# Windowed attention in an eight-core AdaLN block: scores and values per head on 64x32 tiles of TensorE instead of per head pair with zero blocks, square sums by VectorE, and a new order of the work

## The chip, the cores and the metric

One Trainium2 chip, all eight of its cores, one program. The metric is device microseconds of the slowest core, from the median of several runs. Everything is float32 (the projections in the fp32r format, as a high and a low part), except the mask, which is bfloat16.

## What is computed

A layer norm with modulation, a quaternion attention over 2048 tokens, then another modulated norm and six layers of windowed attention with a gated feed-forward. The part around the change is one layer's attention (heads of 64, windows of 32 tokens that look at themselves and the window before):

```python
q, k, v = split(x @ Wqkv)              # 16 heads x 64
q = l2norm(q) * qs;  k = l2norm(k) * ksc
q = q * cos * scale + rotate_half(q) * sin * scale
k = k * cos / scale + rotate_half(k) * sin / scale
sim = einsum('bhwie,bhwje->bhwij', bq, bk2) * 8   # 32 queries, 64 keys of two windows
attn = softmax(where(mask, -max, sim))
out = einsum('bhwij,bhwje->bhwie', attn, bv2) @ Wo
x = out + x;  x = ffn(shift_tokens(x)) + x
```

## The kernel before

Each core takes 512 tokens that end at its own part of the sequence, as four tiles of 128 tokens. The layers run over `TILES`, a list of (layer, tile) pairs: four tiles in the first layer and three in each of the other five, so G = 19 steps. All that a step needs of the layer below is the output of the tile three places earlier in this list (`needs`), and so the steps are one software pipeline: while the feed-forward of step g runs, the attention of g + 1 and the projections of g + 2 run beside it.

Each engine has its instructions in an order written out by hand: a loop over g at the end of its block, with helper calls for g, g + 1, g + 2 and so on (POOL, ACT, PE and DVE each have one). Every helper waits on semaphores for what it reads and for the bank or buffer that it writes. An engine takes its instructions strictly in that order.

One step goes through these helpers. `round_x` and `rest_of_x` (DVE, L1397, L1403) split x into a high and a low part. `project` (PE, L937) makes six blocks of 512 columns, each from three matmuls: q in blocks 0 and 1 (banks 0, 1), k in blocks 2 and 3 (the same banks, so they wait for `rotate`), v in blocks 4 and 5. `square` (ACT, L624) writes the squares of q and k to `sq`; `rotate` (DVE, L1431) multiplies a block of q or k by its tables, after its square; `evac_v` (ACT, L629) takes v out. `fold_squares` (POOL, L421) adds the two halves of each head's squares, `square_sums` (DVE, L1440) reduces the folded half to 32 sums, `guard_sums` (L1446) bounds them, and `inv_norms` (L1191 to L1198) is an inverse root in eight small chained instructions. `add_halves` and `unit` (POOL, L409, L428) finish q and k. PE transposes them (L952, a helper that the transposes of q, k, p and o share), ACT takes them to `qT` and `kT` (`evac_q` L659, `evac_k` L670). `kT` has two copies of the 128 partitions: copy 0 holds the first head of a pair in partitions 0 to 63 and zeros below, copy 1 the second head in 64 to 127 and zeros above. So one matmul over 128 partitions gives both heads of a pair, 128 columns wide, and `vf` is built in the same way for the values. `carry_k` (L654) moves the last window of keys to the front, scaled, for the next tile.

`scores` (PE, L1005) does 4 head pairs x 4 windows per call, each to a 32-partition slice of a bank, added on a mask that `mask_scores` (L994) wrote. Then `row_max` (DVE, L1461), `shift_by_max` (L1467), `probabilities` (ACT, L682), `row_sums` and `inv_sums` (DVE, L1471, L1475), the transposes of p, `evac_p` (ACT, L687), `values` (PE, L1050), `output` (DVE, L1481), the transposes of o, `evac_o` (ACT, L692), `project_o` (PE, L1070), `add_x` (DVE, L1493). The feed-forward is `ffn_centre` (PE, L1078), `ffn_scale` and `ffn_square` (ACT, L701, L696), `ffn_variance` (PE, L1083), `ffn_variances` (DVE, L1517), `ffn_inv_deviation` and `ffn_diagonal` (POOL, L452, L457), `ffn_spread` (PE, L1088), `ffn_normalise` (DVE, L1522), `ffn_gates` (PE, L1109), `ffn_gelu` (ACT, L708), `ffn_gated` (DVE, L1532), `ffn_out` (PE, L1118), `ffn_add_x` (DVE, L1542). `load_table` (ACT, L676) changes between the tables of Exp and Gelu, twice a step. Beside this, `weights` splits the next layer's weights (ACT L597, POOL L392), `table_half` makes its rotary tables (POOL, L398), and SyncE moves v through DRAM (`move_v`) to give each window its frame of 64 tokens. At step `AFTER` = 4, a shorter computation (`light_...`) gives the keys that come ahead of the first tile of layer 1.

## Time and profile before

| | us |
|---|---|
| median of the runs shown (460.38, 462.01, 500.7) | 462.01 |
| the profiled execution: its own time | 460.53 |
| its span, on the slowest core (core 2) | 458.0 |
| spans of the eight cores | 454.4 to 458.0 |

The profile is of one execution. The span goes from the first to the last instruction of a core; 2.5 us of the execution's own time lie around it. PE is TensorE's matmul, PEld its weight load, DVE is VectorE, ACT is ScalarE, POOL is GpSimd. A float32 matmul shows as two records of PE and two of PEld, a transpose as one of each.

### The profile page before, as it was taken

The page shows a single profiled execution, that of the slowest core. Times are in us where ns is not written, and L with a number is a line of the kernel's source. Part 1 is how long each engine was busy: PE and PEld are TensorE (multiplying, and loading weights), DVE is VectorE, ACT ScalarE, POOL GpSimd, SP SyncE. Part 2 cuts the span into 40 slices and gives each one's busy share as a digit, 9 for nine tenths or more (in the row PEclk, how much of TensorE's full clock was granted, in tenths as well). Part 3 has the DMA queues.
Part 4 walks back from the last instruction along what each step waited for, and adds up shares of the span by engine and source line. Part 5 has one row for each costly group of instructions (what it writes and reads, how often), then busy time and mean ns, then how long its engine had stood idle before and what let it go on. Part 6 is the DMA issues. An engine that isn't in the chain of part 4 may idle for free.

```text
span 458.0 us, 11570 instructions; the slowest of 8 cores (454.4 to 458.0 us)
## 1 busy us (share of the span) xinstructions
PE 401.0 (88%) x4372; PEld 326.0 (71%) x4391; DVE 341.4 (75%) x769; ACT 319.4 (70%) x574; POOL 323.1 (71%) x255
## 2 busy tenths in 40 slices
PE   2967679799989989999999999999999999998774
PEld 2645468587677768777787787877878778786663
DVE  4797794768788757878879788797886888867432
ACT  2661123668697858779787787887878978678642
POOL 6599373786969966696976969769688696567100
PEclk9967575999999989999999999999999999999887
DMA  7952614141534435452465533635336235142200
GB/s 185 264 208 63 219 60 80 44 96 50 136 92 95 119 79 146 180 140 81 107 154 172 139 99 102 185 133 134 114 113 172 93 69 139 48 94 89 52 0 17
DMA packets 24245, 52.22 MB, mean 114 GB/s; under 512 B 2784, under 2 KB 7072, under 8 KB 24192
## 3 DMA queue, kind: packets, MB, share of 16 engines
q1 hardware_dynamic: 24192, 51.50, 40.6%
q8 instruction: 35, 0.57, 0.5%
q14 instruction: 18, 0.15, 0.1%
HBM read 41.07 MB, written 10.42 MB: 112 GB/s over the span
## 4 chain that ended last, share of the span: by engine, by line
PE 73%; ACT 10%; DVE 8%; issue 3%; POOL 2%; DMA 2%; SPq 1%; POOLq 0%; DVEq 0%; ACTq 0%
PE ps L937 16%; PE ps L952 15%; PE ps L1005 9%; PE ps L1050 8%; PE ps L1070 8%; PE ps L1109 6%; ACT pr L682 4%; PE ps L1118 3%; ACT vs L629 2%; PE ps L1078 2%; DMA tr<-in_x 2%; PE ps L994 1%; PE ps L1083 1%; ACT tr L545 1%; ACT kT L670 1%
## 5 line engine op out<-in xcount | busy, mean ns | idle before, releaser
L1431 DVE TENSOR_TENSOR tr<-ps,tabl 128x1024 f32<-128x1024 f32 x76 | 91.3, 1222 | 38.8 <-ACT sq L624 38.8
L428 POOL TENSOR_TENSOR u<-u,rn 128x1024 f32<-128x1024 f32 x38 | 71.6, 1906 | 64.4 <-DVE rn L1198 64.4
L409 POOL TENSOR_TENSOR u<-tr 128x512 f32<-128x512 f32 x76 | 96.1, 1279 | 12.4 <-DVE tr L1431 12.4
L624 ACT ACTIVATE sq<-ps 128x512 f32<-128x512 f32 x76 | 45.4, 599 | 46.8 <-PE ps L937 44.8
L937 PE MATMUL ps<-whi,xs 128*128 128x512 f32 x228 | 73.3, 403 | 0.0
L937 PE MATMUL ps<-wlo,xs 128*128 128x512 f32 x114 | 53.5, 469 | 1.6 <-DVE xs L1403 1.5
L937 PEld LDWEIGHTS ps<-whi,xs 128*128 128x128 f32 x228 | 44.7, 196 | 7.2
L676 ACT ACT_TABLE_LOAD x38 | 48.8, 1283 | 0.7
L421 POOL TENSOR_TENSOR sq<-sq 128x1024 f32<-128x1024 f32 x19 | 45.1, 2372 | 2.6 <-ACT sq L624 2.6
L670 ACT ACTIVATE kT<-ps 64x512 f32<-64x512 f32 x76 | 44.8, 589 | 2.2 <-PE ps L952 0.8
L1005 PE MATMUL ps<-kT,qT 128*32 128x128 f32 x1216 | 42.3, 281 | 2.9 <-ACT kT L647 1.7
L1050 PE MATMUL ps<-vf,pT 128*32 128x128 f32 x1216 | 41.9, 279 | 2.1 <-ACT pT L687 1.9
L1070 PE MATMUL ps<-od,wo 128*128 128x128 f32 x304 | 42.3, 282 | 0.7 <-ACT od L692 0.7
L392 POOL TENSOR_TENSOR wlo<-wraw,whi 128x1024 fp32r<-128x1024 f32 x18 | 42.6, 2374 | 0.0
L952 PE MATMUL ps<-cst,u 128*128 128x128 f32 x304 | 40.5, 277 | 1.4 <-POOL u L428 1.4
L952 PEld LDWEIGHTS ps<-cst,u 128*128 128x128 f32 x304 | 35.7, 143 | 7.8 <-POOL u L428 3.7
L1070 PEld LDWEIGHTS ps<-od,wo 128*128 128x128 f32 x304 | 36.8, 191 | 4.8 <-issue 3.8
L952 PE MATMUL ps<-cst,pr 128*128 128x128 f32 x152 | 25.6, 293 | 15.3 <-ACT pr L682 15.3
L1005 PEld LDWEIGHTS ps<-kT,qT 128*32 128x32 f32 x1216 | 31.9, 112 | 9.1 <-ACT kT L670 4.9
L1050 PEld LDWEIGHTS ps<-vf,pT 128*32 128x32 f32 x1216 | 31.4, 111 | 9.7 <-ACT pT L687 6.1
L1461 DVE TENSOR_REDUCE mx<-ps 128x8 f32<-128x512 f32 x38 | 26.1, 687 | 11.5 <-PE ps L1005 11.5
L952 PEld LDWEIGHTS ps<-cst,pr 128*128 128x128 f32 x152 | 16.5, 144 | 23.1 <-ACT pr L682 19.2
(202 smaller groups left out, 824.7 us busy)
## 6 DMA issues: line engine op xcount, KB each, us to landing
vf<-v_scratch SPq DMA_DIRECT2D x76, 256.0 KB, 5.4
v_scratch<-vs SPq DMA_DIRECT2D x19, 512.0 KB, 2.7
wraw<-in_wqkv SPq DMA_DIRECT2D x18, 512.0 KB, 7.3
wo<-in_wo SPq DMA_DIRECT2D x6, 512.0 KB, 8.7
w<-in_w SPq DMA_DIRECT2D x6, 341.0 KB, 9.3
w<-in_w SPq DMA_DIRECT2D x6, 192.0 KB, 8.6
od<-in_w SPq DMA_DIRECT2D x3, 341.0 KB, 3.7
tr<-in_x SPq DMA_DIRECT2D x3, 256.0 KB, 7.6
```

The lines of the kernel that those rows point to most:

```text
L409: pool.tensor_tensor(uh[:, j, :, :, lo], th[:, j, :, 0, :, lo], th[:, j, :, 1, :, hi], ALU.add).then_inc(added, 1)
L421: pool.tensor_tensor(sh[:, :, 0, :], sh[:, :, 0, :], sh[:, :, 1, :], ALU.add).then_inc(folded, 1)
L428: pool.tensor_tensor(x, x, rn[:, g % 2, j * H:(j + 1) * H].unsqueeze(2).broadcast_to([P, H, DH]), ALU.mult).then_inc((q_normed, k_normed)[ ...
L624: act.activation(sq[:, c * 512:c * 512 + 512], ps[:, QK_BANK[c], :], ACT.Square).then_inc(squared, 1)
L670: act.activation(kT[r, a, 4 * b:4 * b + 4, W:W + P], bank(T_BANK[b])[r], ACT.Copy).then_inc(k_evac, 1)
L676: act.activation(table_out[:, int(function == ACT.Exp), g:g + 1], table_in[:, :], function)
L937: mm = pe.matmul(ps[:, (QK_BANK + V_BANK)[c], :], xs[:, g % 2, x, :], w[TILES[g][0] % 2][:, cols], start=(i == 0), stop=(i == 2))
L952: mm = pe.transpose(ps[:, bk, j * P:j * P + P], src[:, (4 * b + j) * P:(4 * b + j + 1) * P], ident)
L1005: mm = pe.matmul(ps[W * w:W * w + W, S_BANK[b], j * P:j * P + P], qT[:, hp, W * w:W * w + W], kT[:, :, hp, W * w:W * w + 2 * W], start=Fal ...
L1050: mm = pe.matmul(ps[W * w:W * w + W, O_BANK[b], j * P:j * P + P], pT[:, hp, W * w:W * w + W], vf[:, :, w, hp * DH:hp * DH + DH], start=Tru ...
L1070: mm = pe.matmul(ps[:, Y_BANK, Y_COL:Y_COL + P], wo[L % 2][:, k, :], oT[:, k, :], start=(k == 0), stop=(k == HP - 1))
L1431: v.tensor_tensor(tr[:, c, :, :].rearrange("p s (h d) -> p s h d", d=DH), q, cs, ALU.mult).then_inc(rotated, 1)
```

## The change

`kT` and `vf` lose their second copy and the zeros. A score matmul now takes one head: 64 partitions, 32 queries, 64 keys. The two heads of a pair (a = 0 and 1) lie in different halves of the partitions and go to different PSUM banks. The values are done in the same way, and v's columns and Wo's rows are reordered on the host to fit. Both calls of `row_max` and of `output` now wait for both calls of `scores` or `values`, as each bank is written by both. `evac_k` copies all 128 partitions at once (two calls a step in place of four), and `carry_k` copies half as many elements. The fold on POOL goes: `square_sums` becomes two reductions on DVE over full heads, one for q and one for k. The four orders of the instructions are new.

```diff
-        vf = sb("vf", [P, 2, NW, HP * DH])
+        vf = sb("vf", [P, NW, HP * DH])
-        kT = sb("kT", [P, 2, HP, W + P])
+        kT = sb("kT", [P, HP, W + P])
...
-            def fold_squares(g):
-
-                sh = sq[:, :].rearrange("p (h s d) -> p h s d", s=2, d=DH // 2)
-                pool.wait_ge(squared, 4 * g + 4)
-                pool.tensor_tensor(sh[:, :, 0, :], sh[:, :, 0, :], sh[:, :, 1, :], ALU.add).then_inc(folded, 1)
-
...
-                r = slice(DH * a, DH * a + DH)
-                act.activation(kT[r, a, 4 * b:4 * b + 4, W:W + P], bank(T_BANK[b])[r], ACT.Copy).then_inc(k_evac, 1)
-                if g == AFTER and (b, a) == (1, 1):
+                act.activation(kT[:, 4 * b:4 * b + 4, W:W + P], bank(T_BANK[b]), ACT.Copy).then_inc(k_evac, 1)
+                if g == AFTER and b == 1:
...
-                for j in range(4):
-                    hp = 4 * b + j
+                for hp in range(4 * n, 4 * n + 4):
                     for w in range(NW):
-                        mm = pe.matmul(ps[W * w:W * w + W, S_BANK[b], j * P:j * P + P], qT[:, hp, W * w:W * w + W],
-                                       kT[:, :, hp, W * w:W * w + 2 * W], start=False, stop=True, skip_group_check=True)
+                        for a in range(2):
+                            r = slice(DH * a, DH * a + DH)
+                            mm = pe.matmul(ps[W * w:W * w + W, S_BANK[a], hp * 2 * W:(hp + 1) * 2 * W], qT[r, hp, W * w:W * w + W],
+                                           kT[r, hp, W * w:W * w + 2 * W], start=False, stop=True, skip_group_check=True)
                 mm.then_inc(scored, 1)
...
                     for w in range(NW):
-                        mm = pe.matmul(ps[W * w:W * w + W, O_BANK[b], j * P:j * P + P], pT[:, hp, W * w:W * w + W],
-                                       vf[:, :, w, hp * DH:hp * DH + DH], start=True, stop=True)
+                        for a in range(2):
+                            r = slice(DH * a, DH * a + DH)
+                            mm = pe.matmul(ps[W * w:W * w + W, O_BANK[a], j * DH:(j + 1) * DH], pT[r, j, W * w:W * w + W],
+                                           vf[r, w, j * DH:(j + 1) * DH], start=True, stop=True)
                 mm.then_inc(av_done, 1)
...
+            def square_sums(g, j):
+
+                v.wait_ge(squared, 4 * g + 2 * j + 2)
+                v.tensor_reduce(ss[:, j * H:(j + 1) * H], sq[:, j * INNER:(j + 1) * INNER].rearrange("p (h d) -> p h d", d=DH), AX, ALU.add).then_inc(sq_summed, 1)
+
```

The new orders, from the loops of the four engines (all steps live; one name stands for one call, in order):

- POOL, body g: unit(g, 1), weights(g+3), add_halves(g+1, 0, 0), ffn_inv_deviation(g-1), ffn_diagonal(g-1), add_halves(g+1, 0, 1), table_half(g+3), add_halves(g+1, 1, 0), add_halves(g+1, 1, 1), unit(g+1, 0).
- ACT, body g: evac_p(g, 0), ffn_gelu(g-1, 0), ffn_gelu(g-1, 1), evac_p(g, 1), ffn_gelu(g-1, 2), load_table(Exp), evac_o(g, 0), carry_k(g+1), evac_o(g, 1), weights(g+4), square(g+2, 0), square(g+2, 1), evac_q(g+1, 0), evac_q(g+1, 1), square(g+2, 2), evac_k(g+1, 0), evac_k(g+1, 1), ffn_scale(g), ffn_square(g), evac_v(g+2, 0), square(g+2, 3), evac_v(g+2, 1), probabilities(g+1), load_table(Gelu).
- PE, body g: project_o(g, 0), project(g+2, 0), project(g+2, 1), project_o(g, 1), transpose_q(g+1, both), project(g+2, 2), transpose_k(g+1, both), ffn_centre(g), scores(g+1, 0), scores(g+1, 1), ffn_variance(g), project(g+2, 4), project(g+2, 3), project(g+2, 5), ffn_spread(g), ffn_gates(g, 1), ffn_gates(g, 0), transpose_p(g+1, both), values(g+1, 0), values(g+1, 1), ffn_out(g), mask_scores(g+2), transpose_o(g+1, both).
- DVE, body g: inv_norms(g+1, 0 to 2), output(g, 0), inv_norms(g+1, 3), output(g, 1), inv_norms(g+1, 4), ffn_add_x(g-1), inv_norms(g+1, 5), round_x(g+2), inv_norms(g+1, 6), rest_of_x(g+2), inv_norms(g+1, 7), rotate(g+2, 0), add_x(g), rotate(g+2, 1), square_sums(g+2, 0), rotate(g+2, 2), row_max(g+1, 0), ffn_variances(g), row_max(g+1, 1), shift_by_max(g+1), ffn_normalise(g), rotate(g+2, 3), row_sums(g+1), square_sums(g+2, 1), inv_sums(g+1), ffn_gated(g, 0), ffn_gated(g, 1), guard_sums(g+2), ffn_gated(g, 2).

## Rows read from the trace of the kernel before

**Rows 1.** The page: busy time of each engine, and the chain by engine

```profile
PE 401.0 (88%) x4372; PEld 326.0 (71%) x4391; DVE 341.4 (75%) x769; ACT 319.4 (70%) x574; POOL 323.1 (71%) x255
...
PE 73%; ACT 10%; DVE 8%; issue 3%; POOL 2%; DMA 2%; SPq 1%; POOLq 0%; DVEq 0%; ACTq 0%
```

**Rows 2.** Busy time in stretches: PE, PEld, DVE, ACT, POOL, then granted clock

```profile
160.00:179.00 19.00, 16.68 (x200) 13.72 (x201) 12.50 (x31) 13.28 (x25) 11.90 (x10) 0.91 0.33 94
...
255.00:274.00 19.00, 18.04 (x220) 14.66 (x220) 15.28 (x33) 15.68 (x29) 15.44 (x13) 1.00 0.40 110
```

**Rows 3.** Timeline of DVE: start, us, line, operation

```profile
242.03 1.23 DVE L1467 TENSOR_TENSOR pr<-ps,mx 128x1024 f32<-128x1024 f32 x1
...
253.13 2.37 DVE L1431 TENSOR_TENSOR tr<-ps,tabl 128x1024 f32<-128x1024 f32 x2 [1.07 <-ACT sq L624]
256.04 1.23 DVE L1431 TENSOR_TENSOR tr<-ps,tabl 128x1024 f32<-128x1024 f32 x1 [0.53 <-ACT sq L624]
...
258.34 0.69 DVE L1461 TENSOR_REDUCE mx<-ps 128x8 f32<-128x512 f32 x1 [0.47 <-PE ps L1005]
260.05 0.16 DVE L1517 TENSOR_SCALAR fvar<-ps 128x1 f32<-128x1 f32 x1 [1.02 <-PE ps L1083]
...
260.85 1.22 DVE L1467 TENSOR_TENSOR pr<-ps,mx 128x1024 f32<-128x1024 f32 x1
...
263.32 1.21 DVE L1471 TENSOR_REDUCE rs<-pr 128x16 f32<-128x1024 f32 x1
264.56 0.25 DVE L1475 RECIPROCAL ri<-rs 128x16 f32<-128x16 f32 x1
264.73 1.16 DVE L1440 TENSOR_REDUCE ss<-sq 128x32 f32<-128x1024 f32 x1
...
269.69 0.29 DVE L1403 TENSOR_TENSOR xs<-xT,xs 128x128 fp32r<-128x128 f32 x1
```

**Rows 4.** Timeline of PE: start, us, line, operation

```profile
244.40 0.66 PE L952 MATMUL ps<-cst,pr 128*128 128x128 f32 x4 [0.79 <-ACT pr L682]
244.89 1.49 PE L1109 MATMUL ps<-fxn,w 128*128 128x128 f32 x12
...
250.62 1.16 PE L1070 MATMUL ps<-od,wo 128*128 128x128 f32 x8
251.53 0.47 PE L937 MATMUL ps<-wlo,xs 128*128 128x512 f32 x1
...
257.19 1.08 PE L1005 MATMUL ps<-kT,qT 128*32 128x128 f32 x32
258.20 0.49 PE L1078 MATMUL ps<-xa,cst 128*128 128x128 f32 x2
```

**Rows 5.** Timeline of PE, only 257.22 to 257.32: records under way then

```profile
257.19 0.32 PE L1005 MATMUL ps<-kT,qT 128*32 128x128 f32 x4
```

**Rows 6.** Groups of instructions: mean time of one record by shape

```profile
L1005 PE MATMUL ps<-kT,qT 128*32 128x128 f32 x1216 | 42.3, 281 | 2.9 <-ACT kT L647 1.7 <-ACT kT L670 1.1
L1070 PEld LDWEIGHTS ps<-od,wo 128*128 128x128 f32 x304 | 36.8, 191 | 4.8 <-issue 3.8 <-ACT od L692 0.9
L1005 PEld LDWEIGHTS ps<-kT,qT 128*32 128x32 f32 x1216 | 31.9, 112 | 9.1 <-ACT kT L670 4.9 <-issue 2.1
...
L898 PE MATMUL ps<-wraw,xT 128*32 128x512 f32 x8 | 1.1, 605 | 0.0
```

**Rows 7.** Timeline of ACT, around the copies of the keys

```profile
252.50 0.60 ACT L624 ACTIVATE sq<-ps 128x512 f32<-128x512 f32 x1
...
255.93 2.44 ACT L670 ACTIVATE kT<-ps 64x512 f32<-64x512 f32 x4
```

**Rows 8.** The fold on POOL, among the groups of 255 to 274

```profile
L421 POOL TENSOR_TENSOR sq<-sq 128x1024 f32<-128x1024 f32 x1 | 2.4, 2367 | 0.0
```

**Rows 9.** Timeline of PE in the last step

```profile
430.54 0.49 PE L1088 MATMUL ps<-fdiag,cst 128*128 128x128 f32 x2 [1.61 <-POOL fdiag L457]
432.13 1.11 PE L952 MATMUL ps<-cst,pr 128*128 128x128 f32 x4 [1.10 <-ACT pr L682]
433.04 2.77 PE L1109 MATMUL ps<-fxn,w 128*128 128x128 f32 x12
...
442.87 1.16 PE L1070 MATMUL ps<-od,wo 128*128 128x128 f32 x8 [0.69 <-ACT od L692]
```

**Rows 10.** All `shift_by_max` of the span: duration min/median/max, first and last start

```profile
L1467 DVE TENSOR_TENSOR pr<-ps,mx x19: 1224/1225/1227, 85.3 to 429.8; 128x1024 f32<-128x1024 f32 x19
```

More of the change, by code:

```diff
@@ L644, in light_keys @@
                 act.wait_ge(scored, 2 * AFTER)
-                for a in range(2):
-                    r = slice(DH * a, DH * a + DH)
-                    act.activation(kT[r, a, :, 0:W].rearrange("p (c j) n -> p c j n", c=2), ps[r, A_BANK, 0:4 * LW].rearrange("p (j c n) -> p c j n", c=2, n=W), ACT.Copy,
-                                   scale=cst[r, C_KS:C_KS + 1]).then_inc(l_k_evac, 1)
+                act.activation(kT[:, :, 0:W].rearrange("p (c j) n -> p c j n", c=2), ps[:, A_BANK, 0:4 * LW].rearrange("p (j c n) -> p c j n", c=2, n=W), ACT.Copy,
+                               scale=cst[:, C_KS:C_KS + 1]).then_inc(l_k_evac, 1)
             def carry_k(g):
@@ L653, in carry_k @@
                 after(act, scored, 2 * g)
[L654 removed]
+                act.activation(kT[:, :, 0:W], kT[:, :, P:P + W], ACT.Copy, scale=cst[:, C_KS:C_KS + 1]).then_inc(k_carried, 1)
             def evac_q(g, b):
@@ L715, in _ @@
             act.wait_ge(in_prm, 16)
-            for g in range(-5, G):
-                if live(g + 2):
+            for g in range(-4, G + 1):
+                if live(g):
+                    evac_p(g, 0)
+                if live(g - 1):
+                    ffn_gelu(g - 1, 0)
+                    ffn_gelu(g - 1, 1)
+                if live(g):
+                    evac_p(g, 1)
+                if live(g - 1):
+                    ffn_gelu(g - 1, 2)
+                if live(g):
+                    load_table(ACT.Exp, g)
+                    evac_o(g, 0)
+                if live(g + 1):
+                    carry_k(g + 1)
+                if live(g):
+                    evac_o(g, 1)
+                if live(g + 4):
+                    weights(g + 4)
+                if live(g + 2):
+                    square(g + 2, 0)
+                    square(g + 2, 1)
+                if live(g + 1):
+                    evac_q(g + 1, 0)
+                    evac_q(g + 1, 1)
+                if live(g + 2):
+                    square(g + 2, 2)
+                if live(g + 1):
+                    evac_k(g + 1, 0)
+                    evac_k(g + 1, 1)
+                if live(g):
+                    ffn_scale(g)
+                    ffn_square(g)
+                if live(g + 2):
+                    evac_v(g + 2, 0)
                     square(g + 2, 3)
-                    evac_v(g + 2, 0)
+                    evac_v(g + 2, 1)
                 if live(g + 1):
@@ L1128, in _ @@
             pe.wait_ge(cleared, 7)
-            for g in range(-3, G):
+            for g in range(-2, G):
                 if live(g):
-                    transpose_o(g, 1)
+                    project_o(g, 0)
                 if live(g + 2):
+                    project(g + 2, 0)
                     project(g + 2, 1)
+                if live(g):
+                    project_o(g, 1)
                 if live(g + 1):
@@ L1575, in _ @@
                 if live(g + 1):
-                    inv_norms(g + 1, 2)
                     inv_norms(g + 1, 3)
+                if live(g):
+                    output(g, 1)
+                if live(g + 1):
                     inv_norms(g + 1, 4)
@@ L1605, in _ @@
                     shift_by_max(g + 1)
+                if live(g):
+                    ffn_normalise(g)
                 if live(g + 2):
                     rotate(g + 2, 3)
-                if live(g):
-                    ffn_normalise(g)
                 if live(g + 1):
                     row_sums(g + 1)
+                if live(g + 2):
+                    square_sums(g + 2, 1)
+                if live(g + 1):
+                    inv_sums(g + 1)
+                if live(g):
+                    ffn_gated(g, 0)
+                    ffn_gated(g, 1)
+                if live(g + 2):
+                    guard_sums(g + 2)
+                if live(g):
+                    ffn_gated(g, 2)
             for j in range(OUT_TILES):
```

180 lines of the change are left out of this document (52 added, 128 removed).

## The prediction

> **What bounds the kernel now.** I read the page first: PE is busy 88% of the span and carries 73% of the chain that ended last [rows 1]. A share over the whole span mixes stages, so the busy time of one steady stretch comes next: in 255 to 274 PE is busy 18.04 of 19.00 us, while DVE, ACT and POOL have 15.3 to 15.7, and the granted clock is 1.00, which is the 2.4 GHz level [rows 2]. The period of a step is read from the timeline of DVE, from one `shift_by_max` to the next: 260.85 - 242.03 = 18.8 us [rows 3]. PE's busy time scaled to a period is 18.04 x 18.8 / 19 = 17.9 us; its one regular wait is 0.8 us, for the exponentials, ahead of the transposes of p [rows 4]. So a step is a full PE queue plus one stall. The other engines wait for PE or for what PE feeds: DVE's four waits in a period are 1.07, 0.53, 0.47 and 1.02 us [rows 3]. The rest of the span is a start of 85.3 us ahead of the first step's `shift_by_max` and an end of 458.0 - 429.8 = 28 us behind the last one [rows 10]. The 18 periods between them take 344.5 us, 6 more than 18 x 18.8: two steps are longer, those in which the light keys are made.
>
> **Scores and values on 64x32 tiles (PE).** One call of `scores` is 16 matmuls, shown as 32 records, and takes 258.20 - 257.19 = 1.01 us until the next instruction starts [rows 4]. That is 32 ns a record, while the full-width records of `project_o` take (251.53 - 250.62) / 8 = 114 ns each [rows 4]. The four windows lie on four column tiles and run at once: 0.03 us after the first start four records are under way [rows 5]. So a call is 8 waves of 4 records, 126 ns a wave, ends included. What a wave costs by width comes from two rows of the same tile shape: 605 ns for 512 columns, 281 ns for 128 [rows 6], so 0.84 ns a column, 54 ns for 64 columns and 108 ns for 128. The new call has 32 matmuls, 64 records, of 64 columns. No row shows two tiles in different halves of the partitions. If they run beside each other as the column tiles do, it is 8 waves of 8 records, about 55 ns each: 0.45 us. If only four records run at once, it is 16 waves of 55 ns: 0.9 us, nearly what it is. If something else sets the pace it can be far more; the nearest price is the weight load. A load of 128 columns shows 191 ns, one of 32 columns 112 [rows 6], so 0.82 ns a column and 26 ns for 32; were all 64 loads in series, a call would take 1.7 us. I take 0.45 us, by the nearest row: four records that start within 0.03 us in [rows 5] show that neither issue nor weight loads hold tiles apart by 26 ns. Four calls a step: from 4.04 to 1.8 us, PE's work falls from 17.9 to about 15.7 us a period. The bounds of the four calls are 1.8 and 7 us.
>
> Four records that all start between 257.19 and 257.22 are 10 ns apart or less [rows 5]. The Trainium skill, TensorE: Matmul & The Clock Gate, "Wait — 56ns, not 53.3ns?", says that the distance from start to start never falls under about 25 ns, however few the columns. By that rule a new call would be 64 x 25 ns = 1.6 us, an estimate from the page, and PE would get slower. The average of 32 ns a record in [rows 4] would still obey it; those first four records do not.
>
> **Keys (ACT).** Four copies of 64 partitions took 2.44 us [rows 7]; two of 128 are about 1.2, as a 128x512 activation takes 0.60 [rows 7]. `carry_k` halves. ACT gains some 1.5 us a period, and `scores` can start one or two copies earlier. ACT is not the bound, so this pays only as slack and at the start, where the copies of the first keys lie on the chain.
>
> **Square sums (POOL to DVE).** POOL loses 2.4 us a step [rows 8]. It is not on the path in the middle of the span, so that is worth nothing by itself. DVE has one reduction of 1.16 us now, and two over 1024 elements later; the same shape is `row_sums`, 1.21 us [rows 3]. So +2 x 1.21 - 1.16 = +1.26 us of DVE in each step. This is the price of the change, and it decides what is late next.
>
> **The new bound.** In one period DVE works 18.82 - (1.07 + 0.53 + 0.47 + 1.02) = 15.7 us, of which about 0.2 is an edge instruction that not every step has: 15.5. Add 1.26, and take off about 0.3 for the waits that close, since an instruction that does not wait starts some 0.08 us before the one ahead of it ends. That is 16.4 us, more than PE's 15.7. I went through the new DVE order by hand with the durations of the rows. It is dense, with one gap that no order can hide: `rest_of_x` ends, block 0 is projected (0.06 us to start, then 252.50 - 251.53 = 0.97 until its square starts, [rows 4, 7]), squared (0.60, [rows 7]), and only then `rotate` starts. From the end of `rest_of_x` that is about 1.7 us, of which `inv_norms` 7 fills 0.2. So a period of 16.4 + 1.5 = 17.9 us. The other engines fit beside it, though with small slack: the second call of `scores` ends about 0.1 us before `row_max` wants it; the exponentials about 0.1 us before `row_sums`; the first gelu 0.3 us before `ffn_gated`; `project_o` 0 ends just as x is ready for `project` 0. PE's 15.7 us leave it 2.2 us idle a period, in gaps under 0.6 us by this timetable: behind the transposes of p (both heads' values wait for ACT's copies, which have gelus between them), ahead of the transposes of o, and ahead of the gates. The stall for the exponentials goes, because `ffn_gates` stands ahead of the transposes of p. As `row_max` and `output` wait for both calls, DVE's next items behind them wait too (`shift_by_max`, then `ffn_normalise` and `rotate` 3), which the short calls cover. DMAs: the frames of v are stored and loaded in the same number and size, and queued behind the same semaphores; SyncE's queue has the same items.
>
> **The sum.** Each period is 18.8 - 17.9 = 0.9 us shorter. From the first shift to the last there are 18 periods, 85.3 to 429.8 us. 18 x 0.9 = 16.2 us. The light keys need one copy in place of two and stand behind two key copies in place of four, three copies of 2.44 / 4 = 0.6 us less [rows 7]; of these 1.8 us I count 1, as the rest of that step's extra work stays. At the start the two saved copies are 0.8 us. At the end, PE ran the gates at half rate (12 records in 2.77 us against 1.49, [rows 4, 9]), so records shown there cost double; `project_o` 1 ended 13 us after the last shift [rows 9, 10], and with both value calls side by side and the feed-forward's output behind them I count about 2 us less. Together 20 us: 460.5 - 20 = 440.5 us for the profiled execution, which is 1.5 us under the median shown. I keep 440.
>
> **The rivals.**
> *Two rows of tiles do not overlap.* A call is 0.9 us: PE has 17.5 us of work, and the second `scores` ends 0.8 us later, 0.7 of it past the slack. The period is about 18.5, 18 x 0.6 = 11 us more: 451 us. For it: no row shows the overlap. Against it: the two heads share neither partitions nor banks. The Trainium skill, TensorEngine Tiling (Array Packing), "Gotcha 1: PSUM Pressure", says that row tiles cannot use one PSUM bank at the same time; no run here shows it yet.
> *Each record has a fixed cost, of weight load or of issue.* This is the one that ends slower: at 1.7 us a call PE has 13.9 + 4 x 1.7 = 20.7 us and is the bound again; (20.7 - 18.8) x 18 = 34 us more than before, less 3 of the other gains: 492 us. It decides from 13.9 + 4h = 18.8, h = 1.2 us a call, 19 ns a record. The 25 ns of the page cited above would land here too: (13.9 + 6.4 - 18.8) x 18 - 3 = 24 us over before, 485, an estimate; of this rival's chance it has less than half, as [rows 5] speak against it.
> *The clock falls.* PE has more idle time. Behind 1.61 and 1.10 us of idle the gates took 2.77 us for 1.49, so half rate [rows 9]; and the stretch 160 to 179, with a stall for the keys, had a clock of 0.91 [rows 2]. Were gates and transposes of p at half rate in every step, that is 1.3 + 0.5 us, 0.3 of it covered: a period of 19.4 and 467 us. Against it: 0.79 us of idle in each step does not do it now [rows 2, 4].
> *The tight places slip.* Half a microsecond a step lost in waits that the hand-made timetable has at zero: 449 us.
>
> **How the numbers follow.** The forecast has 0.58 (434 to 446), the tight places 0.12, no overlap of rows 0.12, the clock 0.09, the fixed cost 0.09. The range reaches down to 431, for a period of 17.4 us (DVE 16.0 plus 1.4), and up to 458, which takes in both cases near 450. A measurement can tell 2%, so 452.8 and 471.3 are the bounds: faster 0.76, within 2% 0.15, slower 0.09.
>
> **What would show it.** A steady period of 17.9 us; a `scores` call of about 0.45 us with up to eight records under way; DVE busy about 16.4 us of a period with one wait of about 1.4 us, ahead of the first `rotate`; L952's wait for the exponentials gone; PE at about 15.7 us. I am wrong if the calls take 0.9 us or more, if the granted clock in the middle is under 1.00, or if DVE has several waits of half a microsecond.

## The result, and the profile after

The changed kernel takes 479.49 us (median of 4 executions, 478.64 to 483.56) against 461.19 us for the kernel before beside it. The ratio is 1.0445, with a 95% interval of 1.03 to 1.0591: it is slower, and the forecast of 440.0 (431 to 458) was wrong. The profiled execution took 478.64 us. The ratio leaves out one execution of the kernel before (500.7 us) and two of the changed kernel in which one die was slower at a lower clock, though some cores had a low clock in all four of the latter.

The page of the kernel after, its slowest core: busy time, the queue that carries instructions (transfers, MB, share), and the chain by engine.

```profile
PE 405.2 (85%) x6823; PEld 340.2 (71%) x6823; DVE 355.7 (75%) x788; ACT 289.4 (61%) x534; POOL 276.0 (58%) x235
...
q8 instruction: 55, 0.90, 0.8%
...
PE 58%; ACT 17%; issue 11%; DVE 7%; POOL 3%; DMA 3%; SPq 1%; POOLq 0%; DVEq 0%; ACTq 0%
```

Against [rows 1], PE's share of the chain fell from 73% to 58%, and "issue", time in which an engine waited for nothing that the profile shows, rose from 3% to 11%. The instruction queue made 35 transfers before and 55 now. The cores of this execution differ, which those of before hardly did (454.4 to 458.0):

```profile
core 1: 476.9 us, clock 0.862
core 2: 461.3 us, clock 0.946
core 3: 453.0 us, clock 0.934
...
core 6: 474.5 us, clock 0.871
```

Busy time in stretches of core 3, then of core 1 (PE, PEld, DVE, ACT, POOL, granted clock, DMA share, GB/s), which answer to [rows 2]:

```profile
160.00:179.00 19.00, 17.68 (x355) 15.18 (x354) 16.59 (x35) 14.16 (x26) 12.95 (x10) 1.00 0.57 170
...
333.00:352.00 19.00, 17.68 (x354) 15.11 (x353) 16.66 (x36) 14.90 (x28) 13.56 (x12) 1.00 0.51 143
```

```profile
160.00:179.00 19.00, 17.96 (x341) 15.24 (x340) 14.30 (x31) 14.07 (x26) 11.35 (x10) 0.81 0.51 123
...
255.00:274.00 19.00, 18.28 (x345) 16.14 (x346) 15.74 (x34) 13.65 (x26) 12.03 (x11) 0.81 0.43 113
```

So two things have to be kept apart. Cores 0, 1, 6 and 7 had a granted clock of 0.81, neither of the two levels 1.00 (2.4 GHz) and 0.50 (1.2 GHz), over some 155 us; they end last. Core 3 never had it, and still spans 453.0 us, where the forecast has 438.

On core 3, a step that nothing disturbs is what the prediction drew. Its timeline of DVE, which answers to [rows 3]:

```profile
333.35 1.22 DVE L1438 TENSOR_TENSOR pr<-ps,mx 128x1024 f32<-128x1024 f32 x1
...
337.16 1.21 DVE L1413 TENSOR_REDUCE ss<-sq 128x16 f32<-128x1024 f32 x1
...
344.85 1.23 DVE L1403 TENSOR_TENSOR tr<-ps,tabl 128x1024 f32<-128x1024 f32 x1 [1.79 <-ACT sq L616]
...
348.01 1.21 DVE L1413 TENSOR_REDUCE ss<-sq 128x16 f32<-128x1024 f32 x1
...
351.64 1.22 DVE L1438 TENSOR_TENSOR pr<-ps,mx 128x1024 f32<-128x1024 f32 x1
```

The period is 351.64 - 333.35 = 18.29 us, with the one wait ahead of the first `rotate`, 1.79 us (forecast 17.9, with 1.4 to 1.5). DVE is busy 16.66 of 19.00 us there, 16.0 a period (forecast 16.4); PE 17.68, which is 17.0 a period, where the forecast has 15.7. PE in the same step, which answers to [rows 4], and then the records under way from 348.50 to 348.60 only, which answer to [rows 5]:

```profile
336.45 1.04 PE L935 MATMUL ps<-cst,pr 128*128 128x128 f32 x8
338.04 1.86 PE L1026 MATMUL ps<-vf,pT 64*32 64x64 f32 x128 [0.56 <-ACT pT L675]
...
348.50 1.51 PE L989 MATMUL ps<-kT,qT 64*32 64x64 f32 x128
349.94 0.38 PE L1059 MATMUL ps<-cst,fsq 128*128 128x1 f32 x2
```

```profile
348.50 0.31 PE L989 MATMUL ps<-kT,qT 64*32 64x64 f32 x11
```

The wait for the exponentials ahead of the transposes of p (now L935) is gone, as forecast. Both calls of `scores` take 349.94 - 348.50 = 1.44 us, 0.72 a call (forecast 0.45, before 1.01). That is 11 ns a record on average: eleven start in 0.1 us. Eight at once in waves of 55 ns would need one each 7 ns. Such waves do occur: every eighth record starts at 348.505, .585, .641, .697, .772, .920, .986 us, so 56 ns apart where it runs freely, with longer steps of up to 148 ns between. What makes these steps longer is open. The two calls of `values` take 339.83 - 338.04 = 1.79 us, in which PE waits 0.36 us for the second copy of p.

What the forecast hadn't is a pause within the calls. PE of core 3, at two places, then busy time and clock behind the first:

```profile
289.11 1.51 PE L989 MATMUL ps<-kT,qT 64*32 64x64 f32 x128
290.54 0.27 PE L1059 MATMUL ps<-cst,fsq 128*128 128x1 f32 x1
293.62 0.27 PE L1059 MATMUL ps<-cst,fsq 128*128 128x1 f32 x1 [2.81 <-issue]
...
366.66 1.29 PE L989 MATMUL ps<-kT,qT 64*32 64x64 f32 x103
368.80 0.43 PE L989 MATMUL ps<-kT,qT 64*32 64x64 f32 x25 [0.86 <-issue]
```

```profile
293.60:297.50 3.90, 3.88 (x12) 3.14 (x12) 1.98 (x3) 1.20 (x2) 3.10 (x4) 0.59 0.00 0
```

Between two records of one call (`ffn_variance`, right behind the scores), with no wait for a semaphore, PE stops for 2.81 us and goes on partly at the 1.2 GHz level (clock 0.59). I numbered all of TensorE's instructions in the trace (records of PE and PEld, and waits for semaphores) and put the packets of the instruction queue beside them. The longest six pauses of core 3, each from the start of the record before to the start of the next, some 0.2 us more than the idle time in the profile:

```
resumed at  pause   line   number of instruction   mod 256   16 KB transfer before it
129.77      1.31    L1026  2491                    187       127.5 to 128.4
197.51      1.18    L1059  5051                    187       195.2 to 196.2
205.74      0.91    L1026  5307                    187       203.1 to 204.3
272.06      1.37    L989   7867                    187       269.4 to 270.5
293.62      3.07    L1059  8635                    187       291.2 to 292.3
368.80      1.07    L989   11451                   187       366.5 to 367.5
```

Every pause stands at the same place of a block of 256 instructions, and a block is one transfer of 16 KB: 64 bytes an instruction. (On two of the eight cores the trace lacks 19 of TensorE's records, and there the number drifts down from 187 to 169.) Each time a transfer has landed 1.3 to 1.6 us ahead. In general a transfer leaves once the border before it is passed, on this core up to 7 us behind it. In two of the six pauses (197.51 and 293.62) the block before was the pair of score calls alone and used up in 1.4 to 1.5 us; in the others it held one dense pair, lasted 4 to 7 us, and the transfer left 3 to 6 us late. In the kernel before, core 3, a block lasts 9 to 14 us; transfers leave up to 9.3 us late there too, and PE never has to wait for one.

What goes with a late transfer shows in the same traces, though no experiment changed it. On the six cores whose records are complete, 73 transfers of the changed kernel left over 3.5 us behind the border. Meanwhile the DMA engines were over 60% busy in 29 of the 73, and in 34 they were under 30% busy but a pause had just ended; where they were that quiet and no pause came before, none of 148 was as late. Two late ones, from the border to the start of the transfer, the first of the kernel with its borders at the ends (below), the second of the changed kernel, both on core 3 (the last two numbers are the DMA share and GB/s):

```profile
171.87:178.71 6.84, 6.59 (x47) 5.79 (x47) 4.08 (x14) 4.40 (x8) 4.54 (x3) 1.00 0.97 225
```

```profile
197.51:203.09 5.58, 5.13 (x32) 4.22 (x31) 4.85 (x7) 4.26 (x7) 4.48 (x6) 1.00 0.24 97
```

### The profile page after: what moved, and what is told of

It is laid out like the page before. It is cut to its first block, busy times and chain, and to the rows that moved or that the text cites. A ratio compares the mean times of both kernels' runs of the same rounds, so it can differ in the third digit from the quotient of the medians.

```text
span 476.9 us, 16430 instructions; the slowest of 8 cores (453.0 to 476.9 us)
## 1 busy us (share of the span) xinstructions
PE 405.2 (85%) x6823; PEld 340.2 (71%) x6823; DVE 355.7 (75%) x788; ACT 289.4 (61%) x534; POOL 276.0 (58%) x235
## 4 chain that ended last, share of the span: by engine, by line
PE 58%; ACT 17%; issue 11%; DVE 7%; POOL 3%; DMA 3%; SPq 1%; POOLq 0%; DVEq 0%; ACTq 0%
PE ps L920 18%; PE ps L935 8%; PE ps L1046 8%; PE ps L989 6%; ACT L664 4%; PE ps L1026 4%; PE ps L1094 4%; ACT pr L670 3%; DMA row<-in_row 3%; ACT pT L675 2%; PE ps L977 2%; ACT od L680 2%; ACT fg L696 2%; PE ps L1085 2%; PE ps L1059 1%
## 5 line engine op out<-in xcount | busy, mean ns | idle before, releaser
L920 PE MATMUL ps<-whi,xs 128*128 128x512 f32 x228 | 78.4, 428 | 0.0
L621 ACT ACTIVATE vs<-ps 128x512 f32<-128x512 f32 x38 | 22.7, 598 | 54.9 <-PE ps L920 54.2
L1046 PEld LDWEIGHTS ps<-od,wo 128*128 128x128 f32 x304 | 41.0, 205 | 9.1 <-ACT od L680 7.7
L1413 DVE TENSOR_REDUCE ss<-sq 128x16 f32<-128x1024 f32 x38 | 45.9, 1208 | 0.0
L1026 PE MATMUL ps<-vf,pT 64*32 64x64 f32 x2432 | 35.3, 236 | 12.3 <-ACT pT L675 7.0
L935 PE MATMUL ps<-cst,u 128*128 128x128 f32 x304 | 42.3, 286 | 1.2 <-POOL u L422 1.2
L1026 PEld LDWEIGHTS ps<-vf,pT 64*32 64x32 f32 x2432 | 28.0, 111 | 21.1 <-ACT pT L675 16.8
L1085 PE MATMUL ps<-fxn,w 128*128 128x128 f32 (+1 forms) x228 | 35.1, 312 | 7.5 <-DVE fxn L1493 6.9
L446 POOL TENSOR_TENSOR frs<-fvar,exponent 128x1 f32<-128x1 f32 x19 | 10.8, 568 | 52.5 <-DVE fvar L1488 52.5
L935 PEld LDWEIGHTS ps<-cst,u 128*128 128x128 f32 x304 | 37.3, 147 | 4.7 <-POOL u L422 2.1
L680 ACT ACTIVATE od<-ps 128x512 f32<-128x512 f32 x38 | 22.5, 593 | 29.0 <-PE ps L935 28.9
L1085 PEld LDWEIGHTS ps<-fxn,w 128*128 128x128 f32 (+1 forms) x228 | 30.4, 203 | 11.6 <-DVE fxn L1493 11.6
L1432 DVE TENSOR_REDUCE mx<-ps 128x8 f32<-128x512 f32 x38 | 25.7, 684 | 16.5 <-PE ps L989 16.4
```

Source lines behind the costliest of these rows:

```text
L920: mm = pe.matmul(ps[:, (QK_BANK + V_BANK)[c], :], xs[:, g % 2, x, :], w[TILES[g][0] % 2][:, cols], start=(i == 0), stop=(i == 2))
L935: mm = pe.transpose(ps[:, bk, j * P:j * P + P], src[:, (4 * b + j) * P:(4 * b + j + 1) * P], ident)
L1026: mm = pe.matmul(ps[W * w:W * w + W, O_BANK[a], j * DH:(j + 1) * DH], pT[r, j, W * w:W * w + W], vf[r, w, j * DH:(j + 1) * DH], start=True ...
L1046: mm = pe.matmul(ps[:, Y_BANK, Y_COL:Y_COL + P], wo[L % 2][:, k, :], oT[:, k, :], start=(k == 0), stop=(k == HP - 1))
L1085: mm = pe.matmul(ps[0:KT[k], bank, k * P:k * P + P], w1[L % 2][:, first + P * k:first + P * k + KT[k]], fxn[:, :], start=True, stop=True)
L1413: v.tensor_reduce(ss[:, j * H:(j + 1) * H], sq[:, j * INNER:(j + 1) * INNER].rearrange("p (h d) -> p h d", d=DH), AX, ALU.add).then_inc(sq ...
```

## The experiments

Theory S, supply: PE starves at borders of instruction blocks that fall around a pair of dense calls. Theory O: the new order (or the sums on DVE) is what brings 0.81 on. The kernels ran in five sessions, each on one chip beside the kernel before; sessions 1 and 3 had the same chip. One table for all; the kernel before takes 459.9 to 460.7 us in each. "Pauses" are the idle times of PE over 0.3 us that the profile puts down to "issue", from 80 to 430 us, the mean of the eight cores of the profile; on the six cores that can be numbered, all but 11 of 706 stand at a border. "Undisturbed" is the mean span of all cores of all executions with a mean clock of 0.90 or over; the last column counts the others. The median is over all executions, so it holds those others too; kernels are compared by the ratio or by "undisturbed". The ratio is blank where too few executions could be compared.

| kernel | session | PE instr. a step | median us | ratio (95%) | pauses us | undisturbed us | cores under 0.90 |
|---|---|---|---|---|---|---|---|
| before | all | 461 | 460.4 | 1 | 0 | 456.4 | 14 of 288 |
| changed, the result above | | 717 | 479.49 | 1.0445 (1.03 to 1.0591) | 12.7 | 458.7 | 20 of 32 |
| changed, again | 1 | 717 | 484.43 | | 13.5 | 458.6 | 22 of 32 |
| new order and sums, old tiles | 1 | 461 | 503.81 | | 0 | 471.9 | 40 of 48 |
| changed, one head of a pair at a time | 1 | 717 | 492.18 | 1.0589 (1.0504 to 1.0674) | 11.3 | 468.5 | 38 of 48 |
| before, each matmul as two | 1 | 717 | 489.14 | 1.0627 (1.0588 to 1.0665) | 15.0 | 480.7 | 0 of 32 |
| changed, fold on POOL | 2 | 717 | 486.76 | 1.0533 (1.0471 to 1.0595) | 12.7 | 472.1 | 30 of 40 |
| before, small tiles for scores | 2 | 589 | 483.24 | 1.0514 (1.0434 to 1.0593) | 19.8 | 476.1 | 0 of 32 |
| changed, old tiles for values | 2 | 589 | 482.38 | | 6.7 | 452.3 | 34 of 48 |
| before, sums on DVE | 2 | 461 | 463.14 | 1.0049 (1.0013 to 1.0086) | 0 | 458.2 | 4 of 40 |
| changed, borders inside the calls | 3 | 768 | 453.74 | 0.9863 (0.9838 to 0.9889) | 5.9 | 445.9 | 0 of 32 |
| the same, borders at the ends | 3 | 768 | 479.95 | 1.0315 (1.027 to 1.0359) | 20.1 | 467.0 | 4 of 32 |
| before, small scores, borders inside | 3 | 640 | 476.07 | 1.0362 (1.0311 to 1.0412) | 8.3 | 466.4 | 0 of 32 |
| changed, zero weights | 3 | 717 | 466.87 | 1.0162 (1.0134 to 1.019) | 12.4 | 458.1 | 0 of 32 |
| changed, a third time | 4 | 717 | 468.74 | 1.0172 (1.0131 to 1.0213) | 13.5 | 460.0 | 0 of 32 |
| borders inside, moved by ten | 4 | 768 | 450.78 | 0.9792 (0.9741 to 0.9843) | 4.1 | 444.4 | 0 of 32 |
| new order, old tiles, zero weights | 4 | 461 | 476.96 | 1.0361 (1.0334 to 1.0388) | 0 | 471.8 | 0 of 32 |
| new order and sums, old tiles, again | 5 | 461 | 503.22 | | 0 | 473.3 | 19 of 40 |
| the same, zero weights, again | 5 | 461 | 476.48 | 1.0335 (1.0309 to 1.0361) | 0 | 471.6 | 0 of 32 |
| borders inside, moved by ten, again | 5 | 768 | 470.56 | 1.0192 (1.017 to 1.0215) | 5.1 | 444.6 | 28 of 48 |

**The first four.** The changed kernel again:

> The changed kernel once more, to see how often its cores run with the granted clock at 0.81 for a long stretch. Theory A (the change brings this clock): in each run some cores have a mean granted clock under 0.88 and a span over 470 us, while the kernel before has none in most runs; time about 479 us. Rival B (chance of that one profile): most runs have all cores over 0.92 and 453 to 461 us of span, time about 460 us.

The new orders and sums with the old tiles (`kT`, `vf`, `evac_k`, `scores`, `values` as before):

> The new orders and the square sums on VectorE stay; scores and values go back to 128x32 tiles with zero blocks (two key copies, two frames of v, the old order of heads). Theory A (the small tiles bring the pauses inside the calls and the clock of 0.81): no pause over 0.3 us inside a call of scores or values, mean clock of every core over 0.92, PE has about 18 us of work a period, so a period of about 18.9 us and 462 us in all, plus or minus 5. Rival C (the new orders are to blame): 475 us or more, with the low clock again.

The changed kernel with the head loop outermost, so that neighbours in the stream share a half of the partitions:

```diff
-                for hp in range(4 * n, 4 * n + 4):
-                    for w in range(NW):
-                        for a in range(2):
+                for a in range(2):
+                    for hp in range(4 * n, 4 * n + 4):
+                        for w in range(NW):
```

> The changed kernel with the loop over the two heads of a pair outermost in both calls: the same number of instructions, but neighbours in the queue share the upper or the lower half of the partitions. If eight tiles at once draw the clock down to 0.81, that goes (all cores over 0.92) and a call takes 0.9 us in place of 0.7: about 462 us. If the number of instructions is to blame, the pauses inside the calls stay as in the changed kernel (4 to 10 us a core) and the clock too.

The kernel before with each matmul of scores and values cut in two of 64 columns (same tiles, same work, twice the instructions):

```diff
-                        mm = pe.matmul(ps[W * w:W * w + W, S_BANK[b], j * P:j * P + P], qT[:, hp, W * w:W * w + W],
-                                       kT[:, :, hp, W * w:W * w + 2 * W], start=False, stop=True, skip_group_check=True)
+                        for a in range(2):
+                            mm = pe.matmul(ps[W * w:W * w + W, S_BANK[b], j * P + 2 * W * a:j * P + 2 * W * a + 2 * W], qT[:, hp, W * w:W * w + W],
+                                           kT[:, a, hp, W * w:W * w + 2 * W], start=False, stop=True, skip_group_check=True)
...
```

> The kernel before, with each matmul of scores and values done as two of 64 columns: same tiles, same order, same columns streamed, twice the instructions in these calls. Theory F (the engine's instructions arrive too slowly for dense calls): pauses of 0.3 us or more appear inside the calls that the kernel before has not, 3 to 10 us in sum, and the time rises by as much, to about 467 us. Without theory F: no pauses and at most 2 us more, 461 to 463 us. The clock stays as before if only the width of the tiles lowers it.

With the old tiles the new order is slower than with the small ones, undisturbed by 471.9 - 458.6 = 13 us, and it has the stretches at 0.81: theory A, that the small tiles bring them, fell. Eight tiles at once are not the reason either: with one head of a pair at a time, where a pair of score calls takes 1.7 us, the stretches stay (38 of 48). The kernel before, cut in two, has no such stretch, and loses 29 us, 15.0 of them in pauses. One of its pauses, core 5:

```profile
188.19 0.65 PE L1006 MATMUL ps<-kT,qT 128*32 128x64 f32 x24 [3.88 <-issue]
```

**The next four**, each with one part of the change alone or undone. The fold back on POOL, in the new order:

> The changed kernel with one thing undone: the sums of squares go back to one fold on GpSimd (some 2.5 us, free there) and one reduction of 1.16 us on VectorE in place of two of 1.21. Theory D (VectorE sets the period of an undisturbed step of the changed kernel, 18.3 us on core 3): the period of undisturbed steps falls by the 1.26 us to about 17.1 to 17.4 us, where TensorE would bound it; the pauses inside TensorE's calls stay (10 to 15 us a core), and the time is about 12 us under that of the changed kernel, 467. Rival T (TensorE sets it, with its waits): the period stays at 18.1 to 18.3 and the time at 477 to 484. On the clock: if the order alone brings the stretches at 0.81, they stay in nearly every execution; if the two reductions did (through the order in which VectorE lets TensorE go), they are gone and the time is 445 to 455.

Old order, small tiles for the scores only:

> The kernel before, in its own order, with its fold on GpSimd, and only the scores on 64x32 tiles (64 matmuls of 64 columns a call in place of 16 of 128; keys kept once, so two evacuations of keys in place of four on ScalarE); the values stay as they were. Theory S (the pauses come from the number of instructions that TensorE must be supplied with, and have a threshold): the extra instructions are half those of the changed kernel, 1.5 a matmul of before in place of 2; few pauses (under 5 us a core), clock as before (0.93 to 0.95), scores 0.72 us a call in place of 1.01, TensorE 0.6 us less a step, time 450 to 458. Rival (every long run of small matmuls starves, whatever the total): two calls of 64 records apart from each other still pause, 10 us or more a core, and the time is 465 to 490, as with every matmul split in two (489).

New order, old tiles for the values only:

> The changed kernel (new order, sums on VectorE) with the values back on 128x32 tiles, two frames with zero halves, 16 matmuls a call; the scores stay on 64x32 tiles. Half of the added instructions are gone. Theory S (supply of instructions with a threshold): pauses fall from about 12 us a core to under 5, the half clock behind them goes too; the undisturbed period rises by at most 0.5 us (values 0.3 us a call dearer on TensorE), and where no stretch at 0.81 falls the span is 450 to 455; the stretches at 0.81 stay, so the median is 470 to 478. Rival (pauses come from the 128 records of the two score calls in a row alone): pauses stay at 10 us or more, and the time at 480 or over.

Old order and old tiles, the two sums on DVE:

> The kernel before, in its own order and with its own tiles, with the sums of squares on VectorE (two reductions of 1.21 us in place of one of 1.16, no fold on GpSimd). Theory D and the rows of before (TensorE sets its period of 18.8 us, VectorE is busy 15.1 us of it): the added 1.26 us lie in VectorE's idle time only if no chain runs through them; I expect 0 to 0.6 us a step, 461 to 471, and a clock as before, 0.93 to 0.95, with no stretch at 0.81. Rival (the sums on VectorE are what costs, in any order): 1.26 us a step in full, 480 or over, as the new order with the old tiles had it (19.75 us a step).

The sums on DVE cost nothing that matters in the old order (ratio 1.0049). In the new order, giving them back made the period longer, 19.0 us at the least in place of 18.3: theory D as I put it failed. The timeline of DVE of that kernel, core 1, shows that one wait became three (the step shown took 19.9 us; in others the first wait is 0.8 us):

```profile
343.50 0.69 DVE L1440 TENSOR_REDUCE mx<-ps 128x8 f32<-128x512 f32 x1 [1.70 <-PE ps L997]
...
349.21 1.22 DVE L1421 TENSOR_REDUCE ss<-sq 128x32 f32<-128x1024 f32 x1 [0.41 <-POOL sq L421]
...
357.34 1.23 DVE L1411 TENSOR_TENSOR tr<-ps,tabl 128x1024 f32<-128x1024 f32 x1 [1.63 <-ACT sq L624]
```

The supply shows where only the scores have small tiles: 64 records a call, two calls apart, and still PE stops for 3.9 us within the second and goes on slowly (a projection record of 0.77 us where [rows 4] has 0.47). Core 4:

```profile
284.76 0.83 PE L1000 MATMUL ps<-kT,qT 64*32 64x64 f32 x60
...
285.94 0.66 PE L1000 MATMUL ps<-kT,qT 64*32 64x64 f32 x40
290.32 0.65 PE L1000 MATMUL ps<-kT,qT 64*32 64x64 f32 x24 [3.72 <-issue]
...
291.35 0.77 PE L931 MATMUL ps<-wlo,xs 128*128 128x512 f32 x1
```

I had expected few pauses, under 5 us, from half the instructions. In the new order they were 6.7 us, in the old one 19.8: the count of instructions isn't what decides. Where the borders fall seems to: here too the pauses inside the calls stand at number 187 of 256.

**Moving the borders.** Small matmuls of no use are put ahead of the values and of their waits for p and for the frames of v, into banks that the values overwrite:

```diff
+FILL = [43, 32, 16, 26, 20, 26, 26, 25, 26, 25, 26, 25, 26, 25, 26, 25, 26, 25, 0]
...
+                    for i in range(FILL[g]):
+                        w, a = i // 2 % NW, i % 2
+                        r = slice(DH * a, DH * a + DH)
+                        pe.matmul(ps[W * w:W * w + W, O_BANK[a], 0:W], identb[r, 0:W], maskb[r, 0, 0, 0:W], start=True, stop=True)
```

> The changed kernel with 16 to 43 small bf16 matmuls more a step on TensorE (32 columns each, on 64x32 tiles, ahead of the values, into a bank that the values then overwrite), so that a step holds 768 of TensorE's instructions, three blocks of 16 KB at 64 bytes each, in place of 717, and the borders of blocks fall inside the two dense pairs of calls in every step (66 instructions behind the start of the values, 191 behind that of the scores). Theory S (the pauses are TensorE waiting for its next block of instructions where the block before it was used up in 1.4 us, since in all traces every pause stands at the same place of a block, instruction 187 of 256): no step has a block used in under 4.5 us, so the pauses fall from about 12 us a core to under 3, the half clock behind them goes, and cores without a stretch at 0.81 span 441 to 447. With stretches at 0.81 the median is 460 to 470. Rival (it is the total of instructions that costs, or the dense calls themselves): 1,000 instructions more give more pauses, 12 us a core or over, and a median of 480 to 490.

With 73 in place of the first 43:

> The same kernel as the one with borders inside the dense calls, same instructions a step (768), but with 30 of the small matmuls more once, ahead of the first values: every border is shifted by 60 instructions, so that one block begins 6 instructions behind the start of the values and ends with them, in every step. Theory S: TensorE pauses at the end of the values in nearly every step, 1 to 3 us each, 20 to 40 us a core in sum, with a half clock behind many; cores span 465 to 485 and the median is 490 to 510. Rival (the place of the borders is of no account): the same time as the kernel with the borders inside, within 4 us.

The kernel before with small tiles for the scores, filled in the same way:

> The old order with the scores on 64x32 tiles and old values (483 us, 8 to 12 us of pauses a core and as much again in half clock), with some 25 small matmuls a step ahead of the values, so that a step holds 640 instructions of TensorE in place of 589 and the borders fall 68 or 196 instructions behind the start of the scores. Theory S: pauses under 3 us a core, clock 0.93 to 0.95 as before with no stretch at 0.81, period 18.6 to 18.9 us, median 454 to 461, at or under the kernel before. Rival (the pauses belong to the small matmuls and not to the borders): 480 or over as without the alignment.

The changed kernel with one line of the host's changed, so that q, k, v, the scores and the attention's output are computed on zeros:

```diff
-        "wqkv": np.concatenate([wqkv[:, :, :2 * INNER], v], 2).reshape(LAYERS * D, 3 * INNER),
+        "wqkv": np.zeros((LAYERS * D, 3 * INNER), f),
```

> The changed kernel, same instructions, with the weights of the q, k and v projections all zero, so that queries, keys, values, scores and the attention's part of the output are computed on zeros. Theory P (the stretches at 0.81 are the chip cutting TensorE's clock for the electrical load, which depends on the numbers): they are rarer or gone, most cores show 0.93 to 0.95, the pauses stay at about 12 us, and the median is 458 to 466. Rival (they follow from the timing of the instructions alone): as many stretches at 0.81 as in the changed kernel, and 478 to 490.

This shows theory S: with 938 instructions more, the kernel runs in 453.74 us, 1.4% under the kernel before; with the same instructions a step and the borders shifted by 60 of them, in 479.95. On undisturbed cores the shift costs 467.0 - 445.9 = 21 us, 14 of them in pauses. What PE waited for under the reason "issue" on core 3, from 80 to 430 us (in total, times, longest), with the borders inside and then with them at the ends, where L1097 is the call behind the values:

```profile
PE ps L990 <- issue: 4.7, 4, 1.9
```

```profile
PE ps L1097 <- issue: 15.0, 17, 1.3
...
PE ps L990 <- issue: 4.8, 8, 1.3
```

The rest was coarser than forecast: pauses fell to 5.9 us, not under 3, and in the old order to 8.3, as the transfer sometimes leaves 3 to 7 us behind the border. In the old order the kernel stayed at 476.07 us for a forecast of 454 to 461, and 466.4 undisturbed is 10 us over the kernel before: pauses fell by 11.5 us, but what the small scores cost there besides is only in part explained.

**The clock.** In session 3 nothing had stretches at 0.81 but the kernel with its borders at the ends (4 of 32), so the changed kernel was run once more, and the next pairs beside each other.

> The changed kernel, unchanged, beside the next two on one chip. If the kernel is what brings the stretches at 0.81: some cores in every execution at a mean clock of 0.81 to 0.88, and 478 to 489 us. If the last session's chip was simply undisturbed: no core under 0.92, 462 to 468.

> The kernel with the borders of blocks inside the dense calls, moved by ten instructions: 56 behind the start of the values and 181 behind that of the scores in place of 66 and 191 (five small matmuls more, once). Theory S: the block that ends in the scores holds ten sparse instructions more, so the few pauses that were left there (0.7 to 4.5 us) shrink; 451 to 454 us. If the kernel as such is free of stretches at 0.81, none here either while the changed kernel beside it has them; if the session was the reason, they appear here too where they appear there, and executions with them are at 465 to 475.

> The new orders and the sums on VectorE with the old tiles, as in the run with the old tiles (503.8 us, all 48 core spans but nine with a stretch at 0.81), and the weights of the q, k and v projections all zero, so that all that follows from them is computed on zeros. Theory P (the clock is cut for the electrical load, which depends on the numbers): no stretch at 0.81, cores at 0.93 to 0.95 with 469 to 474 us, median 474 to 479. Rival (timing of the instructions alone): 0.81 as before and 500 or over.

> The new orders and sums on VectorE with the old tiles, repeated. If the session has stretches at 0.81: 500 to 508 us, as the first time (503.8). If not: 474 to 480, every core at 0.93 to 0.95, as with zero weights (477.0).

> The same with the weights of the q, k and v projections zero, repeated. Theory P (electrical load, so data): 474 to 479 with no stretch at 0.81 even where the kernel beside it, with real weights, shows them. Rival: the same clock and time as the kernel beside it, whatever that is.

> The changed kernel with the borders of blocks inside the dense calls (56 and 181 instructions), repeated. Theory S, no stretch at 0.81: 449 to 454, 1.5 to 2.5 % under the kernel before. If the session has stretches at 0.81 and this kernel too: 463 to 475; if the session has them and this kernel not, 449 to 454.

In session 4 the changed kernel had no such stretch and took 468.74 us. So whether they come hangs on the chip or the hour. The chip alone seems not to decide: sessions 1 and 3 shared one, and with the new order and real weights 100 of 128 core spans were under 0.90 in the first and 4 of 64 in the third, though of other kernels. Session 5 had them, and there the data decide. Busy time and clock from 100 to 240 us, core 0, real weights and then zero weights, same instructions, same chip:

```profile
100.00:240.00 140.00, 129.52 (x1399) 109.97 (x1399) 100.99 (x209) 99.11 (x176) 82.86 (x65) 0.80 0.39 100
```

```profile
100.00:240.00 140.00, 123.33 (x1534) 102.40 (x1535) 111.67 (x236) 108.60 (x195) 91.29 (x73) 1.00 0.42 108
```

Of 40 core spans 19 were below 0.90 with real weights, of 32 none with zero weights, and the undisturbed cores span the same (473.3 and 471.6 us). So with the same instructions the numbers decide whether 0.81 comes. They are not all: with the same numbers and tiles, the new order had it on 40 of 48 core spans in session 1 and the kernel before on 4 of 56. The kernel with its borders inside isn't immune: 28 of 48 there, and 470.56 us. The Trainium skill, TensorE: Matmul & The Clock Gate, "Part 1: The HAM clock gate", tells of a peak-current limiter that takes a whole die to 13/16 once three of its cores run dense matmuls, and that zeros do not trip it; value and zeros agree with these runs (0.81, none of 32), the extent does not: here it was pairs of cores, cores 0, 1, 6 and 7 in the profile after, with core 3 untouched.

## Why the prediction was wrong, by its steps

- *The bound now.* Right, as far as rows go.
- *Scores and values on 64x32 tiles.* Rows of tiles do overlap (11 ns a record, 128 in 1.44 us), so the rival "do not overlap" and that of a fixed cost from 19 ns both fell. The size was off: 0.72 us a call for 0.45, four times 0.27 = 1.1 us of PE a step, most of the 17.0 for 15.7, and within its slack.
- *Square sums.* +1.26 us of DVE was said to be the price of the change. Alone, in the old order, it is 0.1 us a step. In the new order the experiment moved a chain rather than a load, so what the sums cost there stays open.
- *The new bound, 17.9 us.* Right within 0.4: 18.29 on core 3 after, and 17.9 to 18.3 in most steps of the filled kernel. The core of that kernel that had no pause at all, core 4, has the span of the forecast (458 - 20 = 438 us):

```profile
core 4: 438.0 us, clock 0.943
core 5: 452.4 us, clock 0.922
```

```profile
L1441 DVE TENSOR_TENSOR pr<-ps,mx x19: 1223/1224/1225, 83.5 to 412.6; 128x1024 f32<-128x1024 f32 x19
```

  First shift 83.5 for 84.5, 18 periods of 329.1 us for 327.3, and 25.4 us behind the last for 26.2.
- *The sum.* This is the step that failed: "together 20 us" took it for granted that PE is given its instructions. Two terms are missing. One is the supply: 13.5 us of pauses a core in session 4, and the half clock behind them. The changed kernel against the filled one, both in session 4, is 468.74 - 450.78 = 18 us. It alone turns the gain into a loss of 8 us. The other is the clock at 0.81, which the rival "the clock falls" had only as 0.50 behind idle time: in session 1 the changed kernel is at 484.43, in session 4 at 468.74, so some 16 us, and the filled kernel pays 20 (470.56 - 450.78). Of the prediction's signs of being wrong this one came, a clock under 1.00 in the middle. (A small slip without effect: `project_o` 1 starts 13 us after the last shift and ends 14.2 after it [rows 9, 10].)
- *By part*, on undisturbed cores: the new orders with their sums cost 471.9 - 456.4 = 15.5 us; the small tiles give back 471.9 - 444.4 = 27.5 where the supply nearly keeps up, and 13 where it doesn't. The change pays as a whole or not at all: the order alone loses, and so do small tiles for the scores in the old order.
- *Which it could have seen.* The page of before has the queue of instructions; 35 transfers for some 9,200 of TensorE's instructions is a block of 256, and a pair of calls with 256 instructions in 0.9 us was in the forecast.

```profile
q8 instruction: 35, 0.57, 0.5%
```

  And one of the three executions shown took 500.7 us (its clock is not on record; one of 499.33 us in session 1 had 0.79 to 0.83 on four cores): the kernel was near a second clock already. Why the new order, with PE no busier, goes over that edge more often (40 of 48 cores against 4 of 56 in session 1) is open. No experiment changed the order piece by piece.

## What to carry to other kernels

Before cutting matmuls small, count the engine's instructions between borders of 256: a block that is used up faster than the next one arrives (here 2.7 to 8 us from one border to the next block's use in the six pauses shown, and longer where DMA traffic held the transfer up) stops the engine, and the clock falls behind it. Spread dense calls apart, or lay the borders inside them, and look for pauses with the reason "issue" that recur at one number modulo the block. And time a dense all-core kernel on more than one chip and at more than one time: the same filled kernel has a ratio of 0.9792 in one session and 1.0192 in another, by the clock alone (444.4 and 444.6 us undisturbed).

## What the runs showed that was not expected

Records of small tiles start 11 ns apart on average, where the Trainium skill, TensorE: Matmul & The Clock Gate, "Wait — 56ns, not 53.3ns?", has a floor of about 25 ns from start to start; the measurement decides here. An instruction block of 16 KB takes 0.9 to 1.8 us to transfer and, where PE waits for it, is mostly in use 1.2 to 1.6 us after it lands; the Trainium skill, Runtime: NRT & Kernel Launch, "Terms", has the refill in blocks of that size, and the 187 modulo 256 in every kernel agrees. Sixty useless instructions, put in once in the first step, made a difference of 21 us on undisturbed cores.
